# Row maxima of an attention: one VectorE instruction over two PSUM banks in place of two over one bank each

**Trace summary.** How to read it: one execution, slowest core, us unless ns; L and a number is a source line. 1 busy time by engine, 2 the same in 40 slices (tenths; PEclk the granted TensorE clock), 3 DMA queues, 4 the chain that set the end, 5 groups by cost and what they waited for, 6 DMA issues and landing times. The chain is left out here.

```text
span 1218.7 us, 17905 instructions; the slowest of 8 cores (1184.5 to 1218.7 us)
## 1 busy us (share of the span) xinstructions
PE 940.9 (77%) x6828; PEld 391.0 (32%) x6828; DVE 889.1 (73%) x1645; ACT 507.3 (42%) x539; POOL 397.4 (33%) x439
## 2 busy tenths in 40 slices
PE   5815066998989898888899774767699999998743
PEld 3412022333333333333333232533233333332332
DVE  5602279997979899898999446874778887874187
ACT  1501201544545445445455651222046666656411
POOL 3101312645646455545644542012001111111220
PEclk9967587998989989899999896875689999998866
DMA  7998982418162332517121223014522322301121
GB/s 155 115 157 125 233 108 36 74 37 117 37 101 54 69 51 59 95 37 118 37 63 36 83 61 113 35 52 98 121 40 49 49 50 50 49 17 50 58 72 70
DMA packets 84634, 92.41 MB, mean 76 GB/s; under 512 B 28872, under 2 KB 55832, under 8 KB 84324
## 3 DMA queue, kind: packets, MB, share of 16 engines
q1 hardware_dynamic: 79786, 85.53, 38.0%
q10 hardware_dynamic: 4266, 5.47, 1.6%
q0 software_dynamic: 496, 0.26, 0.1%
HBM read 64.10 MB, written 25.96 MB: 74 GB/s over the span
## 5 line engine op out<-in xcount | busy, mean ns | idle before, releaser
L1133 ACT ACTIVATE Aprob<-Asc 128x1024 f32<-128x1024 f32 x256 | 261.6, 1025 | 294.1 <-DVE Asc L1192 293.0
L1145 DVE TENSOR_REDUCE Amx<-Amp 128x1 f32<-128x512 f32 x464 | 306.7, 682 | 44.0 <-PE Amp L1286 36.5
L1081 POOL TENSOR_TENSOR Anear<-Agates,tabs 128x484 f32<-128x484 f32 (+2 forms) x256 | 240.1, 940 | 231.2 <-DVE Asc L1192 203.8
L1280 PE MATMUL Amp<-AKA,AQA 99*128 99x512 bf16 (+5 forms) x636 | 187.7, 340 | 63.2 <-DMA AKA<-rows 35.0
L1145 DVE TENSOR_REDUCE Cmx<-Cmp 128x1 f32<-128x512 f32 (+3 forms) x276 | 174.6, 661 | 42.6 <-PE Cmp L1274 24.4
L1133 ACT ACTIVATE Cprob<-Csc 128x1024 f32<-128x1024 f32 (+4 forms) x176 | 150.0, 872 | 120.6 <-PE Csc L1242 120.2
L1192 DVE TENSOR_TENSOR Asc<-Asc,Anear 128x484 f32<-128x484 f32 (+2 forms) x256 | 154.0, 602 | 44.0 <-PE Asc L1250 29.4
L1321 PE MATMUL Aop<-Aprob,AVA 128*32 128x256 f32 x2048 | 168.5, 404 | 8.9 <-ACT Aprob L1133 8.3
L1250 PE MATMUL Asc<-AQA,AKA 99*128 99x512 bf16 (+9 forms) x704 | 160.3, 332 | 7.3 <-ACT Aprob L1133 6.7
L1280 PEld LDWEIGHTS Amp<-AKA,AQA 99*128 99x128 bf16 (+1 forms) x636 | 53.3, 99 | 213.0 <-DVE Amx L1145 100.6
L1057 POOL TENSOR_SCALAR_AFFINE_SELECT Cprob<-Cprob 128x512 f32<-128x512 f32 x64 | 40.6, 634 | 248.0 <-ACT Cprob L1133 248.0
(11 more groups left out here) (215 smaller groups left out, 926.9 us busy)
## 6 DMA issues: line engine op xcount, KB each, us to landing
Agates<-gate SPq DMA_DIRECT2D x16, 1024.0 KB, 8.2
AQA<-q SPq DMA_DIRECT2D x48, 128.0 KB
AKA<-k SPq DMA_DIRECT2D x42, 128.0 KB
CQA<-q SPq DMA_DIRECT2D x36, 128.0 KB
v<-vt SPq DMA_DIRECT2D x2, 2048.0 KB, 30.4
AVA<-v SPq DMA_DIRECT2D x8, 512.0 KB, 14.6
o<-group_out SPq DMA_DIRECT2D x64, 64.0 KB, 2.1
item<-o SPq DMA_DIRECT2D x4, 1024.0 KB, 5.2
```

Source lines behind the costliest of these rows:

```text
L1081: pool.tensor_tensor(near[:, u % 2, 0:hi - lo], gates[:, g, lo:hi], tabs[:, hg * G + g, place], ALU.mult).then_inc(s_prod, 1)
L1133: act.activation(prob[:, j % 2, heads[0]:heads[-1] + 1, lo:], score_view(u, heads, lo), ACT.Exp).then_inc(s_exp, 1)
L1145: vec.reduce_max(mx[:, lo // BANK, heads[0]:heads[-1] + 1, i], max_bank(n, u)[:, 0:len(heads) * (hi - lo)].rearrange("p (g c) -> p g c", g ...
L1280: x = pe.matmul(bank[:, base + c0:base + c1], rows[0:rowcount], KA[hg][0:rowcount, g, c0:c1], start=(c0 == lo), stop=True, skip_group_chec ...
```

**Starting point.**

| | before |
|---|---|
| median of 3 runs | 1208.22 us (1207.23 to 1223.27) |
| profiled execution: its span (slowest core, core 3) | 1218.7 us |
| spans of the other cores | 1184.5 to 1209.8 us |
| busy share of the span | TensorE 77%, VectorE 73%, ScalarE 42%, GpSimd 33% |
| VectorE busy, 290 to 350 us | 55.76 of 60 us |
| TensorE busy, 290 to 350 us | 54.57 of 60 us, granted clock 0.94 |
| VectorE busy, 470 to 530 us | 52.90 of 60 us |
| TensorE busy, 470 to 530 us | 52.15 of 60 us, granted clock 0.94 |
| all maxima over 512 keys in A | 464 instructions, 306.7 us |

**Computes.**

```python
gated_bias = gate_out * pos_bias[None]          # bias by bucket of (key - query)
scores = jnp.einsum('bhid,bhjd->bhij', q, k) * scale + gated_bias
attn = jax.nn.softmax(scores, axis=-1)          # maximum and sum over 1024 keys
out = jnp.einsum('bhij,bhjd->bhid', attn, v)
```

**Change tried.** In A a maximum unit is one head and 128 queries over all 1024 keys, 32 units a group in place of 64. Its PSUM buffer is both banks of `mp`, and one VectorE instruction reduces it. The last step that joined two halves goes. In group 0 there are four buffers of two banks in place of eight of one. The causal attention stays as it was.

```diff
 def max_units(causal):
+    if not causal:
+        return [(i, (g,), 0, N) for i in range(NT) for g in range(G)]
...
+        whole_mp = mp[:].rearrange("p k c -> p (k c)")
...
+        M_STEPS = 5 if causal else 4
...
-        FIRST_BANKS = 8
+        FIRST_BANKS = 8 if causal else 4
+        BANKS = 2 if causal else 1
...
         def max_bank(n, u):
+            if not causal:
+                at = u % FIRST_BANKS if n == 0 else 0
+                return whole_mp if at == 0 else sc[:, at - 1] if at < 3 else op[:]
...
-                    vec.tensor_tensor(mx[:, 0, :, halved:], mx[:, 0, :, halved:], mx[:, 1, :, halved:],
-                                      ALU.max).then_inc(s_m, 1)
-                    vec.wait_ge(s_m, 5 * n + 1)
+                    if causal:
+                        vec.tensor_tensor(mx[:, 0, :, NT // 2:], mx[:, 0, :, NT // 2:], mx[:, 1, :, NT // 2:],
+                                          ALU.max).then_inc(s_m, 1)
+                        vec.wait_ge(s_m, M_STEPS * n + 1)
...
-                    pe.wait_ge(s_max, MAX_0 + MU * n + max(u - (FIRST_BANKS if n == 0 else 2) + 1, 1 - MAX_0))
-                    if u in (0, 1) and n == 1:
+                    pe.wait_ge(s_max, MAX_0 + MU * n + max(u - (FIRST_BANKS if n == 0 else BANKS) + 1, 1 - MAX_0))
+                    if u in range(BANKS) and n == 1:
                         pe.wait_ge(s_mT, 1)
-                    elif u == 1 and (not isinstance(n, int) or n > 0):
+                    elif u == BANKS - 1 and (not isinstance(n, int) or n > 0):
                         pe.wait_ge(s_mT, n)
...
-                        for c0, c1, rowcount in ((lo, min(hi, far), K_NEAR), (max(lo, far), hi, K_FAR)):
-                            if c0 < c1:
...
+                        split = min(hi, far)
+                        for c0, c1, rowcount, opens in pieces(((lo, split, K_NEAR), (split, hi, K_FAR))):
+                            x = pe.matmul(bank[:, c0:c1], rows[0:rowcount], KA[hg][0:rowcount, g, c0:c1],
+                                          start=opens, stop=True, skip_group_check=True)
+                        for c0, c1 in cut([], max(lo, P * i - SATURATED + 1), split):
```

More of the change, by code:

```diff
@@ L85, in max_units @@
 def max_units(causal):
+    if not causal:
+        return [(i, (g,), 0, N) for i in range(NT) for g in range(G)]
     units = []
     for i in range(NT):
-        end = P * (i + 1) if causal else N
+        end = P * (i + 1)
         for half in range((end + BANK - 1) // BANK):
@@ L1151, in shift_parts @@
                     flat = mx[:, 0].rearrange("p g i -> p (g i)")
-                    halved = NT // 2 if causal else 0
                     vec.wait_ge(s_max, MAX_0 + MU * (n + 1))
-                    vec.tensor_tensor(mx[:, 0, :, halved:], mx[:, 0, :, halved:], mx[:, 1, :, halved:],
-                                      ALU.max).then_inc(s_m, 1)
-                    vec.wait_ge(s_m, 5 * n + 1)
+                    if causal:
+                        vec.tensor_tensor(mx[:, 0, :, NT // 2:], mx[:, 0, :, NT // 2:], mx[:, 1, :, NT // 2:],
+                                          ALU.max).then_inc(s_m, 1)
+                        vec.wait_ge(s_m, M_STEPS * n + 1)
                     if not isinstance(n, int) or n > 0:
@@ L1160, in shift_parts @@
                     vec.tensor_scalar(mparts[:, 0], flat, -1.0, None, ALU.mult).then_inc(s_m, 1)
-                    vec.wait_ge(s_m, 5 * n + 2)
+                    vec.wait_ge(s_m, M_STEPS * n + M_STEPS - 3)
                     vec.scalar_tensor_tensor(out=mrest[:], in0=flat, scalar=-1.0, in1=mparts[:, 0],
                                              op0=ALU.mult, op1=ALU.subtract).then_inc(s_m, 1)
-                    vec.wait_ge(s_m, 5 * n + 3)
+                    vec.wait_ge(s_m, M_STEPS * n + M_STEPS - 2)
                     vec.tensor_copy(mparts[:, 1], mrest[:]).then_inc(s_m, 1)
-                    vec.wait_ge(s_m, 5 * n + 4)
+                    vec.wait_ge(s_m, M_STEPS * n + M_STEPS - 1)
                     vec.tensor_tensor(mparts[:, 2], mrest[:], mparts[:, 1], ALU.subtract).then_inc(s_m, 1)
@@ L1277, in max_scores @@
                         far = P * i + P + SATURATED - 1
-                        for c0, c1, rowcount in ((lo, min(hi, far), K_NEAR), (max(lo, far), hi, K_FAR)):
-                            if c0 < c1:
[L1280 to L1284, removed]
+                        split = min(hi, far)
[3 more added lines that the diff above has]
+                        for c0, c1 in cut([], max(lo, P * i - SATURATED + 1), split):
                             at = c0 - P * i + BEFORE
-                            x = pe.matmul(bank[:, base + c0:base + c1], DGB[:, i, g, :],
+                            x = pe.matmul(bank[:, c0:c1], DGB[:, i, g, :],
                                           tabsb[:, hg * G + g, at:at + c1 - c0], start=False, stop=True,
@@ L1292, in turn_maxima @@
                 def turn_maxima(n):
-                    pe.wait_ge(s_m, 5 * (n + 1))
+                    pe.wait_ge(s_m, M_STEPS * (n + 1))
                     pe.transpose(mtp[0:3 * G * NT, 0:P], mparts[:].rearrange("p s m -> p (s m)"), identb[:]).then_inc(s_mt, 1)
```

**After the run.** The edit cost 4.1% of the run time.

The kernel became slower: 1258.89 us median (1256.92 to 1268.93) against 1215.74 us for the kernel before in the same series. The ratio is 1.0411, with a 95% interval of 1.0391 to 1.0432, so about 50 us on 1208. It lies outside the range of 1188 to 1245 us. Executions in which the cores of one die show a lower granted clock and run longer are left out of the ratios, though the medians hold them.

What follows compares the result with a forecast made beforehand. VectorE was taken to set the pace before, the alternating fill-and-read loop after: +30 us in the loop, less 1 us in eight groups, about 5 in first maxima and about 7 given back; net +10, so 1218 us, range 1188 to 1245.

Steps and rivals of the forecast that it cites:

- VectorE sets the pace before the change: Middle of the first attention: VectorE is busy nearly all the time, one step takes 1.77 us, TensorE close behind.
- Fill and read alternate after it, and that loop ends last: Maxima of A: both banks form one buffer, so fill and read take turns; VectorE's and TensorE's other work fits inside.
- The size of the loop, 1.95 us: Full step of A's maxima: release 0.05, fill 0.69, read 1.21 us; 0.18 us above today's step, +30 us in all.
- One wide maximum saves up to 0.15 us against a pair: VectorE in A: two maxima of 0.68 us become one of 1024 columns at 1.21 us.
- The gains beside the loop, 20 us in all: Outside the loop: 1 us less in eight groups, about 5 us in first maxima, about 7 us in narrow or longer steps.
- The strongest way to the other side: Fill and read overlap more, saving 0.15 us in 224 pairs (34 us), about 1172 us; faster by over 2%: 0.16.

**Why the prediction was wrong.**

**Main cause.** The kernel is slower because the change turns two buffers into one. By the program's semaphores TensorE may not write the two banks while VectorE reads them, and VectorE may not read before both are full. So each plain step of attention A (one addition to the scores and the maxima beside it) lasts a read, a release and a fill: 1.23 + 0.05 + 0.86 = 2.14 us in place of 1.76 us. With the wide instruction undone and the shared buffer kept, plain steps took 2.20 us and the kernel 1.0565 times (1.0451 to 1.0680) as long as before; with the wide instruction kept and a third bank that lets half a fill overlap, plain steps took 1.79 us and the kernel 0.9805 times (0.9733 to 0.9877) as long. What freed the third bank, folding the sums into one bank (which makes them wrong), changed nothing by itself (0.9961, 0.9906 to 1.0017).

The Trainium skill says in Perfetto Trace Analysis, Matmuls, that independent matmul groups should rotate through PSUM banks so that the reading of one overlaps the next group's matmuls; the runs here agree, and put the price of giving that up in this kernel at 2.20 against 1.76 us a step with the reads left as they were.

**VectorE sets the pace before the change: right.** On core 6 its plain steps were 1.76 us, an addition and two maxima with no gap between them, and most groups took 64.3 us.

**Fill and read alternate after it, and that loop ends last: right.** VectorE waits 0.34 us or a little more for the fill in every plain step, TensorE waits for the read, and shortening the fill by 0.21 us (its bias matmuls left out) shortened the step by 0.21 us.

**The size of the loop, 1.95 us: wrong, and this is the step that failed.** Release, fill and read were forecast as 0.05 + 0.69 + 1.21 us. The term that was mis-sized is the fill: 0.69 us came from 0.45 us for 946 columns, scaled to 1,450, and a fill measured 0.86 us. The 0.45 us was the time from a weight load at 453.33 to the maximum that began at 453.78, and the two belong to different units. This is the stretch of the timeline before the change that shows it, core 3:

```profile
451.43 0.68 DVE L1145 TENSOR_REDUCE Amx<-Amp 128x1 f32<-128x512 f32 x1
...
452.17 0.40 PE L1280 MATMUL Amp<-AKA,AQA 99*128 99x434 bf16 x2
...
452.40 0.35 PE L1286 MATMUL Amp<-tabsb,item 128*128 128x434 bf16 x1
...
452.77 1.04 POOL L1081 TENSOR_TENSOR Anear<-Agates,tabs 128x484 f32<-128x484 f32 x1 [1.29 <-DVE Asc L1192]
453.20 0.66 DVE L909 TENSOR_TENSOR iparts<-iden,iparts 128x32 bf16<-128x32 f32 x1
...
453.34 0.39 PE L1280 MATMUL Amp<-AKA,AQA 99*128 99x434 bf16 x2
...
453.57 0.35 PE L1286 MATMUL Amp<-tabsb,item 128*128 128x434 bf16 x1
```

With two buffers a fill waits for the read two units earlier. The fill at 453.34 was released by the maximum of 452.60, which ended at 453.28; so the maximum at 453.78 is of the unit between them, whose fill began at 452.17. It started at 453.78 because VectorE had a subtraction of the inversions to do from 453.20 on, not because a fill ended. A sign was there: the second fill's bias matmul runs from 453.57 to 453.92 by the profile, past the start of that maximum. After the change the fill takes 0.86 us for 1024 + 484 columns (453.74 to 454.60). A plain step grew by 0.38 us and not by 0.18. Over the 24 steps of a group that hold maxima but no inversion, core 6 took 8.4 us more where 4.3 were forecast; in seven groups that is 29 of the 41 us between forecast and result.

**One wide maximum saves up to 0.15 us against a pair: wrong in size.** Its duration was forecast at 1.21 us and is 1.224. But the pair was priced at 2 x 0.68 us, and durations of VectorE instructions that follow one another overlap. Before the change, from start to start, an addition took 0.57 us (456.14 to 456.71) and the pair of maxima 1.20 us (456.71 to 457.91):

```profile
456.71 1.27 DVE L1145 TENSOR_REDUCE Amx<-Amp 128x1 f32<-128x512 f32 x2
```

With a third bank, where that maximum waits for nothing, the addition takes 0.65 us (476.16 to 476.81) and the wide maximum 1.14 us (476.81 to 477.95). The step is 1.79 us there against 1.77 us: in plain steps nothing is saved. The Trainium skill says in Perfetto Trace Analysis, DVE / Act Engine Instruction, that the profiler's window of such an instruction runs from execution to the acknowledged write, and that the next may begin its prefetch before that end; starts 0.60 us apart with durations of 0.68 us agree.

**The gains beside the loop, 20 us in all: wrong one by one, near in sum.** From the first maximum to the first exponential took 48.8 us before and 47.8 us after on core 4, 1 us less where 5 were forecast. The instruction that joined the halves took 0.23 us, where about 1 us a group was forecast. Steps that were longer for other reasons were to give back 7 us in all. They gave more: the five steps with an inversion (small VectorE instructions that invert a group's sums) 0.7 us a group on core 6 and the group's end 1.1 us, about 13 us in seven groups. That the sum came near, 14 us of 20, is luck.

**The strongest way to the other side.** It was that fill and read overlap, that 0.15 us is saved in 224 pairs, and that the time falls to 1172 us (34 us off 1208 us would be 1174). With two banks they do not overlap. With a third bank they do, and the time fell to 0.9805 of before (about 1185 us), but not by 0.15 us a pair. A group there is 2.5 us shorter. On core 6 the five steps with an inversion fell from 11.9 to 9.6 us in all and the group's end from 8.4 to 6.6 us; the other steps together grew by 1.6 us.

The steps with an inversion gained by their small VectorE instructions on 128 x 32 elements. From start to start the five took 2.54 us a group before and 0.67 us with the third bank. Each of them that took longer than 0.25 us, the reciprocal aside, had begun while a GpSimd instruction ran, and ended 0.03 to 0.05 us after it. The subtraction shown above is one: it ended at 453.86, GpSimd's instruction at 453.81. Its counterpart with the third bank, on core 6, began after GpSimd's instruction had ended (363.76), and was short:

```profile
363.80 0.18 DVE L917 TENSOR_TENSOR iparts<-iden,iparts 128x32 bf16<-128x32 f32 x1
```

At the group's end about 1 us of the gain is TensorE's clock: before, it was granted at 0.50 there for 3 us in most groups of core 6, and those took 64.3 us against 63.3 us without that; with the third bank it was 1.00 at the ends at 382 to 389 and 444 to 451 us. So the kernel with three banks is faster than the one before mainly by small instructions that came to stand elsewhere beside GpSimd's, and by the clock. Neither was planned, and no run here changes one of them alone: these shares are read from the traces and not shown by an experiment.

**What to carry to other kernels.**

Merging two instructions into one also merges what they wait for and what they release: ask first how many buffers are left, and if it is one, price the loop as read plus release plus whole fill, and compare it with today's step. To read a fill time from a trace with rotating buffers, pair fill and read by the count of units, not by neighbourhood in time, and check that the last matmul of the fill ends before the read begins. Price back-to-back VectorE instructions by the distance of their starts, since their durations overlap. And look where small VectorE instructions stand beside GpSimd's: when something else moves, their waits move too, and that can pass for an effect of the change.

**What the runs showed of the hardware.**

One VectorE maximum over 1024 columns in two PSUM banks took 1.224 us, against 0.681 us for 512 columns in one: 0.543 us for 512 more. Within one bank a maximum over 512 columns took 0.133 us longer than one over 384 (0.679 against 0.546 us, in the causal attention before the change), so 0.53 us for 512 columns at the same rate; that leaves about 0.01 us for the border of the banks. In a full queue the gain was smaller than these durations say: 1.14 us from start to start, against 1.20 us for the pair.

Casts, subtractions and the like on 128 x 32 elements in SBUF took 0.17 to 0.19 us on VectorE when no GpSimd instruction ran. Of 5,184 such instructions in the six profiled kernels, on all cores, 2,161 began while a GpSimd instruction ran, and not one of these ended before it: those that took over 0.245 us (1,505, up to 0.975 us) ended 0.034 to 0.051 us after it.
